# One float32 product for the sums of the filter stage, in place of two of reduced precision

## The chip, the cores and the metric

The program runs on one core of a Trainium2 chip. The time is that of one execution on the device, in microseconds (us). Engines are named as the profile names them: PE is TensorE's products and PEld its weight loads, DVE is VectorE, ACT ScalarE, POOL GpSimd, SP SyncE. A program line such as L2736 is a line of the kernel before.

## What is computed

The whole program is four blocks of a graph network with a feed-forward part after each, over 3125 nodes of 256 features and 53125 edges. The change lies in the third graph part. There each edge makes a filter of its 20 attributes, multiplies it with the features of the node at its far end, and the messages are summed over the edges of equal `row`:

```python
def _L2_gnn_ref(x, rbf, Wf1, bf1, Wf2, bf2, ..., ei):
    row, col = (ei[0], ei[1])
    filt = jax.nn.silu(rbf @ Wf1 + bf1) @ Wf2 + bf2
    msg = x[col] * filt
    agg = jax.ops.segment_sum(msg, row, num_segments=x.shape[0])
    ...
```

All arrays are float32.

## The kernel before

Edges lie sorted by `row` and are padded to 26 chunks of 16 tiles, 128 edges in a tile: 416 tiles. `filter_stage` (L2594) makes for every tile the sums of its messages over equal nodes: each edge gets the sum over all edges of its tile that have its node, and a later stage (`merge_stage`) picks and joins them. The stage begins and ends with a barrier of all engines.

Four tiles are a round (`m`, 104 of them; the program calls their number `QUADS`), and a round has two halves `v` of two tiles. The order on every engine is written out by hand, eight rounds (two chunks) to a loop body, and engines meet at semaphores alone.

- GpSimd gathers the far ends' rows from memory, one indirect DMA per tile (L2686), into `far`, which holds two chunks. For each chunk it waits once until the chunk's buffer is free (`chunk_free`).
- SyncE loads the edges of a chunk and sends the chunk's keys (the nodes, turned by TensorE at L2716 and kept by ScalarE) to memory and back, so that each partition has all of them (`keys`, L2661 to L2664).
- TensorE, in each round (`body`, L2752): the filter product of the first half (`filt`, L2723, float32, two products for each tile), half of the hidden layer of the next round (`hidden`, L2709), the sums of the first half of the round before (`total`, L2736), the other half of the hidden layer, the filter product of the second half, four transposes of attributes for the round after the next (`turn_rbf`, L2700), and the sums of the second half of the round before.
- ScalarE, in the same order: the hidden layer's activation (L2791), the copy of the sums to `out` (`take`, L2808), the bias laid into the bank of the next filter product (`relay_bias`, L2795), and the copy of the turned attributes (L2785). `relay_bias` of a half waits until VectorE has read the filter from that bank (`msg_ready`), and `filt` of the next round waits for the bias (`bias_laid`).
- VectorE, in each round: four comparisons that make `same`, a matrix of 128 by 128 for each tile with a one where two edges have the same node (L2894). Before it overwrites `same`, it waits until the sums of two rounds before are done (`summed`, L2892). Then, for each half: `msg`, the filter times the gathered rows (L2901); `msg_high`, the message rounded to the reduced type fp32r (L2905); `msg_low`, what that leaves, also fp32r (L2907). Once in a chunk it also prepares the attributes of the next chunk (`prepare`).

The sums of a tile are `same` times the messages. `same` has the type fp32r and holds ones and zeros; there are two products, one with `msg_high` and one with `msg_low`, added up in the same bank of PSUM:

```python
pe.wait_ge(low_made, m * 2 + v + 1)

pe.wait_ge(copied, m * 2 + v + 1)
for u in (v * 2, v * 2 + 1):
    for part in (msg_high, msg_low):
        last = nc.tensor.matmul(ps[:, SUMS[v], ...], same[:, qb % 2 * 4 + u, :], part[:, qb % 2 * 4 + u, :],
                                start=(part is msg_high), stop=(part is msg_low))
last.then_inc(summed, 1)
```

Two other stages are named below for their products: L2131 and L2179 lie in the attention stage before (`attend1_stage`), where the sums (L2179) are one product of a float32 `same` and float32 messages of 264 columns.

Of the kernel before, what the change touches and what calls it, by code (L numbers as in the profile page):

```python
# [8 lines left out]
F32R = mybir.dt.float32r  # L9
# [4 lines left out]
ALU = mybir.AluOpType  # L14
AX = mybir.AxisListType.X

P = 128
N = 3125
D = 256
# [2574 lines left out]
def filter_stage(core, name, edge_rows, key_rows, table, wf1, bf1, wf2, bf2, partial):  # L2594
# [7 lines left out]
    with Stage(core, name) as st:  # L2602
        nc, ps = core.nc, core.ps
# [9 lines left out]
        hid = st.sb("hid", [P, 2, KD, 4 * P])  # L2613
        key_t = st.sb("key_t", [CT, 2, P])
        keys = st.sb("keys", [P, 2, CT, P])
        same = st.sb("same", [P, 8, P], F32R)
        msg = st.sb("msg", [P, 8, D])
        msg_high, msg_low = st.sb("msg_high", [P, 8, D], F32R), st.sb("msg_low", [P, 8, D], F32R)
        out = st.sb("out", [P, 2, CT, D + 1])
        loaded = st.sem("loaded")  # L2620
        edge_loaded = [st.sem("edge_loaded0"), st.sem("edge_loaded1")]
# [2 lines left out]
        keys_loaded = [st.sem("keys_loaded0"), st.sem("keys_loaded1")]  # L2624
        sp_passed = st.sem("sp_passed")
        names = ("chain", "weights_split", "indexed", "rbf_turned", "rbf_copied", "hid_ready", "hid_done", "keys_turned", "keys_kept", "keys_written", "filtered", "same_made",
                 "bias_laid", "opened", "msg_ready", "high_made", "low_made", "summed", "copied", "chunk_free", "pool_passed")
        (chain, weights_split, indexed, rbf_turned, rbf_copied, hid_ready, hid_done, keys_turned, keys_kept, keys_written, filtered, same_made,
         bias_laid, opened, msg_ready, high_made, low_made, summed, copied, chunk_free, pool_passed) = map(st.sem, names)
        RBF, HIDB, KEYS, FILT, SUMS = 0, (1, 2), 3, (4, 5), (6, 7)  # L2630
        PAIRS = CHUNKS // 2
        QUADS = CHUNKS * 4
# [8 lines left out]
        def within(m):  # L2641

            return not isinstance(m, int) or 0 <= m < QUADS

        with st.block() as block:
# [44 lines left out]
            @block.tensor  # L2690
            def _(pe):
                ident = core.c("ident")

                def turn_rbf(m, qb):

                    if not within(m):
                        return
                    pe.wait_ge(rbf_copied, m + 1)
                    for u in range(4):
                        last = nc.tensor.transpose(ps[0:NG4, RBF, u * P:(u + 1) * P], parts[:, qb // 4 % 2, qb % 4 * 4 + u].rearrange("p a b g -> p (a b g)"), ident)  # L2700
                    last.then_inc(rbf_turned, 1)

                def hidden(m, qb, k):
                    if not within(m):
                        return
                    pe.wait_ge(rbf_copied, m + 2)

                    pe.wait_ge(hid_done, m * 2 + k + 1)
                    nc.tensor.matmul(ps[:, HIDB[k], :], w1_sb[:, k * P:(k + 1) * P], rbf_t[:, qb % 2, :], start=True, stop=True).then_inc(hid_ready, 1)  # L2709

                def turn_keys(c, q):

                    pe.wait_ge(indexed, c + 1)
                    if not isinstance(c, int) or c >= 1:
                        pe.wait_ge(keys_kept, c)
                    nc.tensor.transpose(ps[0:CT, KEYS, 0:P], edge[:, q, :, NG], ident).then_inc(keys_turned, 1)  # L2716

                def filt(m, qb, v):
                    pe.wait_ge(hid_done, m * 2 + 2 + 2)
                    pe.wait_ge(bias_laid, m * 2 + v + 1)  # L2720
                    for u in (v * 2, v * 2 + 1):
                        for k in range(KD):
                            last = nc.tensor.matmul(ps[:, FILT[v], u % 2 * D:(u % 2 + 1) * D], hid[:, qb % 2, k, u * P:(u + 1) * P], w2_sb[:, k, :],  # L2723
                                                    start=False, stop=(k == KD - 1), skip_group_check=True)
                    last.then_inc(filtered, 1)

                def total(m, qb, v):
                    if not within(m):
                        return
                    pe.wait_ge(same_made, m * 4 + 4)  # L2730
                    pe.wait_ge(low_made, m * 2 + v + 1)

                    pe.wait_ge(copied, m * 2 + v + 1)
                    for u in (v * 2, v * 2 + 1):
                        for part in (msg_high, msg_low):
                            last = nc.tensor.matmul(ps[:, SUMS[v], u % 2 * D:(u % 2 + 1) * D], same[:, qb % 2 * 4 + u, :], part[:, qb % 2 * 4 + u, :],  # L2736
                                                    start=(part is msg_high), stop=(part is msg_low))
                    last.then_inc(summed, 1)

                pe.wait_ge(loaded, 112)  # L2740
                for bank in FILT:

                    last = nc.tensor.matmul(ps[:, bank, :], core.c("ident"), w2_sb[:].rearrange("p k d -> p (k d)"), start=True, stop=True)
                last.then_inc(opened, 1)
                pe.wait_ge(weights_split, 1)
                turn_keys(0, 0)
                turn_rbf(0, 0)
                for k in range(KD):
                    hidden(0, 0, k)
                turn_rbf(1, 1)  # L2750

                def body(i):  # L2752
                    for qb in range(8):
                        m = i * 8 + qb
                        filt(m, qb, 0)
                        hidden(m + 1, qb + 1, 0)
                        total(m - 1, qb - 1, 0)
                        hidden(m + 1, qb + 1, 1)
                        filt(m, qb, 1)
                        if qb % 4 == 2 and within(m + 2):  # L2760

                            pe.wait_ge(indexed, i * 2 + qb // 4 + 2)
                        turn_rbf(m + 2, qb + 2)
                        total(m - 1, qb - 1, 1)
                        if qb % 4 == 1 and within(m + 4):
                            turn_keys(i * 2 + qb // 4 + 1, 1 - qb // 4)

                passes(pe, body)
                for v in range(2):
                    total(QUADS - 1, 7, v)  # L2770
# [86 lines left out]
            def _(dve):  # L2857
# [4 lines left out]
                raw, to, low = w1_raw, w1_sb, low_part[0:NG4, 0:1]  # L2862
# [22 lines left out]
                def body(i):  # L2885
                    for qb in range(8):
                        m, q, b = i * 8 + qb, qb // 4, qb % 4
                        if b == 0:
                            dve.wait_ge(keys_loaded[q], i * 16 + 16)
                        if not isinstance(m, int) or m >= 2:  # L2890

                            dve.wait_ge(summed, m * 2 - 2)  # L2892
                        for u in range(4):
                            nc.vector.tensor_scalar(same[:, qb % 2 * 4 + u, :], keys[:, q, b * 4 + u, :], edge[:, q, b * 4 + u, NG:NG + 1], None,  # L2894
                                                    ALU.is_equal).then_inc(same_made, 1)
                        gathered[qb].wait(dve, i * 64 + 64)
                        for v in range(2):
                            at = b * 4 + v * 2
                            to = slice(qb % 2 * 4 + v * 2, qb % 2 * 4 + v * 2 + 2)
                            dve.wait_ge(filtered, m * 2 + v + 1)  # L2900
                            nc.vector.tensor_tensor(msg[:, to, :], ps[:, FILT[v], :].rearrange("p (u d) -> p u d", u=2),  # L2901
                                                    far[:, q, at:at + 2, :], ALU.mult).then_inc(msg_ready, 1)

                            dve.wait_ge(msg_ready, m * 2 + v + 1)
                            nc.vector.tensor_copy(msg_high[:, to, :], msg[:, to, :]).then_inc(high_made, 1)  # L2905
                            dve.wait_ge(high_made, m * 2 + v + 1)
                            nc.vector.tensor_tensor(msg_low[:, to, :], msg[:, to, :], msg_high[:, to, :], ALU.subtract).then_inc(low_made, 1)  # L2907
                        if b == 0:

                            dve.wait_ge(stored[q], i * 16 + 16)  # L2910
                            ch.add(nc.vector.tensor_copy(out[:, q, :, D], edge[:, q, :, NG]))
                            if within(m + 4):
                                prepare(1 - q, i + q)
                        if b == 3:

                            dve.wait_ge(msg_ready, m * 2 + 2)
                            ch.settle()
                            dve.sem_inc(chunk_free, 1)

                passes(dve, body, lambda: ch.loop(PAIRS - 2, 2 + 2 * PER))  # L2920


# [797 lines left out]
```

## Time and profile before

| | us |
|---|---|
| median of 3 runs | 4626.98 (4626.78 to 4627.13) |
| the profiled execution | 4623.37 |
| its span, first to last instruction | 4621.3 |
| filter stage in it: first filter product to last sums | 2338.3 to 2917.0 |

| whole program | busy us | share of the span |
|---|---|---|
| PE | 3647.8 | 79% |
| PEld | 2911.3 | 63% |
| DVE | 2878.9 | 62% |
| ACT | 1704.7 | 37% |
| POOL | 2497.9 | 54% |

Times in the rows below count from the start of the span. The records of a product are those that the chip executes; one product of the program can leave two records. Products are pipelined and their ends are modelled: the busy time of PE is no measure of its peak, and the distance between two starts tells more than the length of one record. A wait is put down to the instruction that released it last.

### The profile page before, as it was taken

To read this page: it belongs to the slowest core of one execution; us is meant where nothing else is said; L and a number is where in the kernel's file an instruction comes from. 1 tells how busy PE (TensorE), PEld (TensorE's weight loads), DVE (VectorE), ACT (ScalarE), POOL (GpSimd) and SP (SyncE) were. 2 spreads that over 40 slices of the span, in tenths; PEclk is the share of its full clock that TensorE was granted. 3 is DMA by queue.
4 is the path that set the end of the run, shared out by engine and by line. 5 is a ranking of instruction groups with operands and counts; after the bars stand their busy time and mean duration, and the time that the engine had idled before them with its cause. 6 is when DMAs were issued, how large, how long until landed. Compare 5 with 4: busy or idle time off the path is not lost. (4 is left out here: it accounts for less than half of the span.)

```text
span 4621.3 us, 75385 instructions
## 1 busy us (share of the span) xinstructions
PE 3647.8 (79%) x20890; PEld 2911.3 (63%) x20890; DVE 2878.9 (62%) x6113; ACT 1704.7 (37%) x3823; POOL 2497.9 (54%) x2542
## 2 busy tenths in 40 slices
PE   5889479869999999527079999479999767777288
PEld 4666357657778888325068888357777656665165
DVE  8987477459889998541178888433333445555753
ACT  3667223203333333112057777243333323333132
POOL 0887657567777777365767777300000177776300
PEclk6555679989999999658589999789999878888589
DMA  5456546179999999445178888410000157776400
GB/s 82 150 183 204 150 141 201 61 234 321 327 331 335 332 337 334 120 111 161 39 205 245 247 246 252 136 65 1 0 0 0 51 163 211 211 210 198 119 14 28
DMA packets 651937, 780.55 MB, mean 169 GB/s; under 512 B 151619, under 2 KB 574259, under 8 KB 648020
## 3 DMA queue, kind: packets, MB, share of 16 engines
q1 hardware_dynamic: 363470, 293.98, 22.2%
q0 software_dynamic: 117920, 308.04, 21.9%
q10 hardware_dynamic: 170374, 176.38, 12.7%
q8 instruction: 90, 1.47, 0.1%
q14 instruction: 83, 0.68, 0.0%
HBM read 510.33 MB, written 272.14 MB: 169 GB/s over the span
## 5 line engine op out<-in xcount | busy, mean ns | idle before, releaser
L1525 POOL DMA_INDIRECT by_dst<-dst_row,place x416 | 457.7, 1100 | 165.3 <-issue 103.5
L2686 POOL DMA_INDIRECT fl_far<-x_table,fl_index x416 | 444.5, 1069 | 150.6 <-issue 126.5
L2097 POOL DMA_INDIRECT a_far<-kv_table,a_index x416 | 440.4, 1059 | 143.8 <-issue 120.9
L2418 POOL DMA_INDIRECT a_far<-src_table,a_index x416 | 415.5, 999 | 131.9 <-issue 118.3
L2723 PE MATMUL ps<-fl_w,fl_hid 128*128 128x256 f32 x1664 | 397.3, 381 | 14.8 <-ACT ps L2795 14.2
L3519 POOL DMA_INDIRECT starts<-p_out,p_at x25 | 24.4, 975 | 706.7 <-issue 705.2
L2131 PE MATMUL ps<-a_w,a_edge_t 128*128 128x256 f32 x1664 | 394.9, 380 | 0.0
L2723 PEld LDWEIGHTS ps<-fl_w,fl_hid 128*128 128x128 f32 x1664 | 308.8, 190 | 58.3 <-issue 19.0
L2131 PEld LDWEIGHTS ps<-a_w,a_edge_t 128*128 128x128 f32 x1664 | 301.0, 191 | 32.6
L1152 ACT ACTIVATE f_hid<-ps,f_bn 128x320 f32<-128x320 f32 x320 | 197.6, 618 | 328.2 <-PE ps L1106 328.2
L1193 DVE SCALAR_TENSOR_TENSOR x_sb<-ps,f_cw,x_sb 128x256 f32 x200 | 96.8, 484 | 344.3 <-PE ps L1117 344.3
L2267 DVE TENSOR_TENSOR a_far<-ps,a_far 128x1024 f32<-128x1024 f32 x208 | 253.8, 1220 | 64.7 <-PE ps L2131 59.8
L2232 ACT COPY a_out<-ps 128x528 f32<-128x528 f32 x208 | 125.1, 602 | 401.7 <-PE ps L2179 401.7
L2472 PE MATMUL ps<-a_msg,a_same 128*128 128x264 f32 x832 | 257.6, 456 | 18.3 <-ACT a_msg L2501 15.5
L1554 POOL DMA_INDIRECT by_src<-a_src_row,a_src_row_place_now x208 | 215.3, 1035 | 79.5 <-issue 39.9
L2142 PE MATMUL ps<-xn_sb,a_spread 128*128 128x256 f32 x832 | 221.4, 388 | 33.0 <-issue 32.5
L2179 PE MATMUL ps<-a_msg,a_same 128*128 128x264 f32 x832 | 232.5, 404 | 11.2 <-ACT a_msg L2221 7.2
L2511 ACT COPY a_out<-ps 128x528 f32<-128x528 f32 x208 | 125.0, 601 | 280.7 <-PE ps L2472 280.5
L2472 PEld LDWEIGHTS ps<-a_msg,a_same 128*128 128x128 f32 x832 | 173.3, 222 | 51.2 <-issue 17.9
L2142 PEld LDWEIGHTS ps<-xn_sb,a_spread 128*128 128x128 f32 x832 | 149.7, 189 | 77.1 <-issue 57.6
L1525 POOL DMA_INDIRECT by_src<-src_row,place x160 | 162.0, 1013 | 66.8 <-issue 43.9
L2179 PEld LDWEIGHTS ps<-a_msg,a_same 128*128 128x128 f32 x832 | 160.9, 198 | 43.7 <-ACT a_out L2232 7.2
(569 smaller groups left out, 9336.3 us busy)
## 6 DMA issues: line engine op xcount, KB each, us to landing
partial<-a_out ACTq DMA_DIRECT2D x208, 546.0 KB
a_edge<-by_dst SPq DMA_DIRECT2D x104, 516.0 KB
partial_f<-fl_out ACTq DMA_DIRECT2D x26, 2056.0 KB
dst_row<-in_edge_attr SPq DMA_DIRECT2D x52, 1024.0 KB
xn_sb<-q_table SPq DMA_DIRECT2D x416, 128.0 KB
fl_keys<-key_rows SPq DMA_DIRECT2D x26, 1024.0 KB
a_keys<-local_rows SPq DMA_DIRECT2D x104, 128.0 KB
m_far<-kv_table SPq DMA_DIRECT2D x15, 640.0 KB, 8.9
```

Source lines behind the costliest of these rows:

```text
L1152: nc.scalar.activation(hid[:, e % 2, layer, m, half * HALF:(half + 1) * HALF], ps[:, n % 4, 0:HALF], ACT.Relu, bias=bn[:, layer, 2, e * KD ...
L1525: self.nc.gpsimd.indirect_dma_start(out=self.table, out_offset=bass.IndirectOffsetOnAxis(ap=self.place[:, n:n + 1], axis=0), in_=self.row[ ...
L1554: self.nc.gpsimd.indirect_dma_start(out=self.table, out_offset=bass.IndirectOffsetOnAxis(ap=self.place_now[:, k, t:t + 1], axis=0), in_=se ...
L2097: gathered[b % 4].count(nc.gpsimd.indirect_dma_start(out=far[:, b, u, :], out_offset=None, in_=kv_table, in_offset=bass.IndirectOffsetOnAx ...
L2131: last = nc.tensor.matmul(ps[:, PROJ[v], t * D:(t + 1) * D], edge_t[:, v, t, k, :], w_sb[:, k, :], start=(k == 0), stop=(k == KD - 1))
L2142: last = nc.tensor.matmul(ps[:, NEAR[v], t * D:(t + 1) * D], spread[:, b % 2, v * 2 + t, :], near[:, b % 4, v * 2 + t, :], start=True, sto ...
L2179: last = nc.tensor.matmul(ps[:, 6 + t, 0:SEG], same[:, s, v * 2 + t, :], msg[:, s % 2, v * 2 + t, :], start=True, stop=True)
L2267: nc.vector.tensor_tensor(kv, e, kv, ALU.add).then_inc(added, 1)
L2418: gathered[b].count(nc.gpsimd.indirect_dma_start(out=far[:, b, u, :], out_offset=None, in_=src_table, in_offset=bass.IndirectOffsetOnAxis( ...
L2472: last = nc.tensor.matmul(ps[:, SUMS[v] + t, 0:SEG], same[:, s, v * 2 + t, :], msg[:, s % 2, v * 2 + t, :], start=True, stop=True)
L2686: gathered[q * 4 + t // 4].count(nc.gpsimd.indirect_dma_start(out=far[:, q, t, :], out_offset=None, in_=table, in_offset=bass.IndirectOffs ...
L2723: last = nc.tensor.matmul(ps[:, FILT[v], u % 2 * D:(u % 2 + 1) * D], hid[:, qb % 2, k, u * P:(u + 1) * P], w2_sb[:, k, :], start=False, st ...
```

## The change

The messages stay as they are, in float32. `same` becomes float32. The rounded high part and the rest are no longer made, and one float32 product for each tile sums the messages. `total` waits for the message itself. Nothing else is moved; the orders on all engines stay as they are written.

```diff
-        same = st.sb("same", [P, 8, P], F32R)
+        same = st.sb("same", [P, 8, P])
         msg = st.sb("msg", [P, 8, D])
-        msg_high, msg_low = st.sb("msg_high", [P, 8, D], F32R), st.sb("msg_low", [P, 8, D], F32R)
...
                     pe.wait_ge(same_made, m * 4 + 4)
-                    pe.wait_ge(low_made, m * 2 + v + 1)
-
+                    pe.wait_ge(msg_ready, m * 2 + v + 1)
                     pe.wait_ge(copied, m * 2 + v + 1)
                     for u in (v * 2, v * 2 + 1):
-                        for part in (msg_high, msg_low):
-                            last = nc.tensor.matmul(ps[:, SUMS[v], u % 2 * D:(u % 2 + 1) * D], same[:, qb % 2 * 4 + u, :], part[:, qb % 2 * 4 + u, :],
-                                                    start=(part is msg_high), stop=(part is msg_low))
+                        last = nc.tensor.matmul(ps[:, SUMS[v], u % 2 * D:(u % 2 + 1) * D], same[:, qb % 2 * 4 + u, :], msg[:, qb % 2 * 4 + u, :], start=True, stop=True)
                     last.then_inc(summed, 1)
...
                             nc.vector.tensor_tensor(msg[:, to, :], ps[:, FILT[v], :].rearrange("p (u d) -> p u d", u=2),
                                                     far[:, q, at:at + 2, :], ALU.mult).then_inc(msg_ready, 1)
-
-                            dve.wait_ge(msg_ready, m * 2 + v + 1)
-                            nc.vector.tensor_copy(msg_high[:, to, :], msg[:, to, :]).then_inc(high_made, 1)
-                            dve.wait_ge(high_made, m * 2 + v + 1)
-                            nc.vector.tensor_tensor(msg_low[:, to, :], msg[:, to, :], msg_high[:, to, :], ALU.subtract).then_inc(low_made, 1)
```

The semaphores `high_made` and `low_made` go with them.

## Rows read from the trace of the kernel before

**Rows 1.** Stretches: us, busy of each engine (instructions), PE's granted clock, DMA share, GB/s.

```profile
2400.00:2900.00 500.00, 489.16 (x2743) 432.47 (x2742) 437.49 (x1017) 352.90 (x658) 389.05 (x365) 1.00 0.86 246
2331.00:2918.00 587.00, 567.36 (x3148) 498.75 (x3147) 503.47 (x1171) 407.05 (x755) 444.52 (x416) 0.99 0.83 237
```

**Rows 2.** Groups by shape, 2331 to 2918: count | busy us, mean ns | idle before, releasers.

```profile
L2686 POOL DMA_INDIRECT fl_far<-x_table,fl_index x416 | 444.5, 1069 | 150.6 <-issue 126.5 <-DVEq L2880 24.1
L2723 PE MATMUL ps<-fl_w,fl_hid 128*128 128x256 f32 x1664 | 397.3, 381 | 14.8 <-ACT ps L2795 14.2 <-ACT fl_hid L2791 0.5
L2723 PEld LDWEIGHTS ps<-fl_w,fl_hid 128*128 128x128 f32 x1664 | 308.8, 190 | 58.3 <-issue 19.0 <-ACT fl_hid L2791 0.9
L2907 DVE TENSOR_TENSOR fl_msg_low<-fl_msg,fl_msg_high 128x512 fp32r<-128x512 f32 x208 | 148.1, 712 | 7.2
...
L2795 ACT COPY ps<-fl_b 128x512 f32<-128x512 f32 x208 | 124.0, 596 | 74.5 <-DVE fl_msg L2901 55.9 <-PE ps L2743 18.5
...
L2905 DVE CAST fl_msg_high<-fl_msg 128x512 fp32r<-128x512 f32 x208 | 95.0, 457 | 7.2
L2894 DVE TENSOR_SCALAR fl_same<-fl_keys,fl_edge 128x128 fp32r<-128x128 f32 x416 | 94.1, 303 | 29.1 <-DMA fl_keys<-key_rows 19.7 <-DVE fl_parts L2878 5.7 <-PE ps L2736 3.1
L2736 PEld LDWEIGHTS ps<-fl_msg_high,fl_same 128*128 128x128 f32 x416 | 78.9, 190 | 4.2 <-issue 1.4
```

**Rows 3.** Waits, 2330 to 2918: who <- for whom: us in total, times, longest.

```profile
DVE fl_same L2894 <- DMA fl_keys<-key_rows: 19.7, 12, 7.2
...
DVE fl_msg L2901 <- DMA fl_far<-x_table,fl_index: 17.6, 9, 3.4
...
PE ps L2723 <- ACT ps L2795: 14.2, 15, 2.5
...
DVE fl_same L2894 <- PE ps L2736: 3.1, 2, 1.6
...
PE ps L2736 <- DVE fl_msg_low L2907: 1.1, 1, 1.1
```

**Rows 4.** L2723's durations (min/median/max ns), then PE's timeline: start, length, [idle before].

```profile
L2723 PE MATMUL ps<-fl_w,fl_hid x1664: 377/379/796, 2338.3 to 2913.6; 128*128 128x256 f32 x185
...
2599.86 0.40 PE L2709 MATMUL ps<-fl_rbf_t,fl_w 80*128 80x512 f32 x1
...
2602.75 1.89 PE L2723 MATMUL ps<-fl_w,fl_hid 128*128 128x256 f32 x8
...
2604.71 0.28 PE L2736 MATMUL ps<-fl_msg_high,fl_same 128*128 128x256 f32 x1
2604.83 0.29 PE L2736 MATMUL ps<-fl_msg_low,fl_same 128*128 128x256 f32 x1
2604.96 0.28 PE L2736 MATMUL ps<-fl_msg_high,fl_same 128*128 128x256 f32 x1
2605.07 0.29 PE L2736 MATMUL ps<-fl_msg_low,fl_same 128*128 128x256 f32 x1
2605.20 0.40 PE L2709 MATMUL ps<-fl_rbf_t,fl_w 80*128 80x512 f32 x1
```

**Rows 5.** The other stage's float32 sums: group, then PE's timeline from 1300 on.

```profile
L2179 PE MATMUL ps<-a_msg,a_same 128*128 128x264 f32 x832 | 232.5, 404 | 11.2 <-ACT a_msg L2221 7.2
...
1304.82 1.05 PE L2179 MATMUL ps<-a_msg,a_same 128*128 128x264 f32 x4
1305.71 0.60 PE L2120 MATMUL ps<-const_sb,a_edge 128*128 128x128 f32 x4
```

**Rows 6.** Timeline of the end of the filter stage.

```profile
2911.41 0.87 DVE L2894 TENSOR_SCALAR fl_same<-fl_keys,fl_edge 128x128 fp32r<-128x128 f32 x4
...
2914.27 0.68 DVE L2901 TENSOR_TENSOR fl_msg<-ps,fl_far 128x512 f32<-128x512 f32 x1
...
2915.45 0.69 DVE L2907 TENSOR_TENSOR fl_msg_low<-fl_msg,fl_msg_high 128x512 fp32r<-128x512 f32 x1
...
2916.68 0.28 PE L2736 MATMUL ps<-fl_msg_low,fl_same 128*128 128x256 f32 x1
```

More of the change, by code:

```diff
@@ L2626, in filter_stage @@
         names = ("chain", "weights_split", "indexed", "rbf_turned", "rbf_copied", "hid_ready", "hid_done", "keys_turned", "keys_kept", "keys_written", "filtered", "same_made",
-                 "bias_laid", "opened", "msg_ready", "high_made", "low_made", "summed", "copied", "chunk_free", "pool_passed")
+                 "bias_laid", "opened", "msg_ready", "summed", "copied", "chunk_free", "pool_passed")
         (chain, weights_split, indexed, rbf_turned, rbf_copied, hid_ready, hid_done, keys_turned, keys_kept, keys_written, filtered, same_made,
-         bias_laid, opened, msg_ready, high_made, low_made, summed, copied, chunk_free, pool_passed) = map(st.sem, names)
+         bias_laid, opened, msg_ready, summed, copied, chunk_free, pool_passed) = map(st.sem, names)
         RBF, HIDB, KEYS, FILT, SUMS = 0, (1, 2), 3, (4, 5), (6, 7)
```

## The prediction

> **What bounds the kernel now.** I read the table of stretches first. In the filter stage TensorE is busy for 489 of 500 us at a granted clock of 1.00, its upper level of 2.4 GHz [rows 1]. VectorE, from which the change takes work, is busy for 87% of the same stretch. Busy time of TensorE is modelled and overlapping, so it needs a second reading: the groups of the stage say what it does [rows 2], the waits how often it stood still [rows 3], and the timeline how far apart its products start [rows 4].
>
> One round of TensorE (four tiles of 128 edges) holds 16 records of the filter product (L2723), two of the hidden product (L2709), eight of the sums (L2736), four transposes (L2700), and every fourth round a turn of keys. From one L2709 to the same place in the next round it is 2605.20 - 2599.86 = 5.34 us [rows 4], and 104 rounds of that are 555 us. In all that time TensorE waited for VectorE's or ScalarE's products for 14.2 us in 15 places, each time for the bias that ScalarE lays (L2795), and once for 1.1 us [rows 3]. So work that TensorE gets longer is paid almost in full, and what VectorE gets shorter can pay back no more than those waits.
>
> There is a second chain nearly as long. GpSimd issues the 416 gathers one behind the other: 444.5 us busy and 126.5 us of issue, with no other wait after the first [rows 2]. That is 571 us, or 4 x (1.069 + 0.304) = 5.49 us for each round, a little more than TensorE's 5.34. TensorE therefore keeps catching up with the gathers: VectorE waits for gathered rows (17.6 us in 9 places), ScalarE for VectorE's message, and TensorE for the bias [rows 3].
>
> **What the change takes from VectorE.** 208 casts (L2905) of 0.457 us and 208 subtractions (L2907) of 0.712 us [rows 2], 243 us in all, 2.3 us of each round. They lie beside TensorE's work; by themselves they are worth nothing. Making `same` in float32 leaves the instruction as it is (303 ns, [rows 2]); even if it became 100 ns longer, VectorE would lose 0.4 us of the 2.3 it wins per round, so I cost it at nothing. The semaphores `high_made` and `low_made` go with the casts.
>
> **What the change does to TensorE.** Before, each of 416 tiles has two products of reduced precision (fp32r), one record each: 832 records. Their starts at 2604.71, 2604.83, 2604.96 and 2605.07, with the next instruction at 2605.20, give 0.49 / 4 = 0.122 us a record [rows 4]. Afterwards each tile has one float32 product. The kernel already has this form twice. L2723 multiplies float32 by float32 with 256 columns and leaves 1664 records for 832 products, two each [rows 2]. L2179 sums the messages of another stage with a float32 `same` in just this way, at 264 columns, and leaves 832 records for 416 tiles [rows 5]. So I expect 832 records again, with as many weight loads as before, and only their spacing changes.
>
> The price of one such record has no row of its own. Below, it is the reduced record's 0.122; above, it is that of the 264-column sums, (1305.71 - 1304.82) / 4 = 0.222 [rows 5]. The nearest row is L2723, of the same 256 columns and type: eight records last 1.89 us and the middle one of all lasts 0.379, so they start (1.89 - 0.379) / 7 = 0.216 apart [rows 4]. I take 0.216. Each record then costs 0.094 us more, and 832 of them +78 us. A round becomes 5.34 + 8 x 0.094 = 6.09 us.
>
> The Trainium skill, "FP8 and Floating Point Precision", section TensorE Precision Notes, counts four passes for a true float32 product. With a pass at the reduced record's price that makes two passes more per tile, an estimate of 416 x 2 x 0.122 = 101 us, and a time near 4714. The trace shows two records of 0.216 for such a product, 0.43 us in place of four passes' 0.49, and the row decides.
>
> **What is given back.** With 6.09 us a round TensorE is slower than the gathers' 5.49, and after the first rounds the gathers run ahead by 0.6 us a round until GpSimd has to wait for a free buffer. VectorE has 2.3 us more room in each round, so the preparation of the next chunk and the wait for keys (19.7 us in 12 places, [rows 3]) no longer reach TensorE through the bias. The 15 waits of 14.2 us are to go; each of them also lets TensorE's pipeline run dry, 0.379 - 0.216 = 0.16 us, so 16.6 us are there to win. The first waits, in which the stage fills, I leave in place, and take 14 us as given back. Bounds: nothing, and all of 16.6.
>
> At the end, VectorE's last message is followed by a cast, a subtraction and four reduced records: from 2914.27 to 2916.96 [rows 6]. The cast and subtraction (1.2 us) go, four records become 0.4 us longer, and the sums of the half before now hold TensorE longer too. I cost the end at nothing; it is under 1 us either way.
>
> **The wait that becomes the next one.** `total` now waits for `msg_ready` where it waited for `low_made`, more than a microsecond earlier, and it comes a round later, so it is not late. VectorE may overwrite `same` and `msg` only when the sums of two rounds before are done (`summed`). That wait, 3.1 us in 2 places now [rows 3], will come in most rounds, because VectorE is ahead and those sums end with TensorE's round. Behind it on VectorE stand four `same` (0.87 us, [rows 6]) and the message; meanwhile TensorE needs 4 x 0.216 = 0.86 us for its next filter half, so the message is asked for when it can start. The bias is laid 0.68 + 0.60 us later [rows 2, 6], some 2.2 us into a round of 6.09, and is wanted at the start of the next. There are more than 3 us of slack: no cost.
>
> The sum: +78 - 14 = +64 us. The profiled execution took 4623.4 us (span 4621.3), so this execution would have taken 4687. The median of the runs stands 3.6 us above it, at 4627.0, and the forecast for the runs is 4627 + 64 = **4691 us**. A difference under 0.2%, 9 us, I call no change.
>
> **The rivals.**
>
> *The waits stay.* If the 15 waits come from something that does not get faster, such as the keys' way through memory and back once a chunk, nothing is given back: 4627 + 78 = 4705. For it speaks that 12 waits for keys fall on 26 chunks; against it that a chunk gets 4 x 0.75 = 3 us longer, more than most of these waits, and that VectorE has room to absorb them.
>
> *Weight loads set TensorE's pace.* Their number does not change, 832 before and after, so the added column time would lie under them. TensorE's pace would be as before, the gathers' 571 us would still set the stage, and the time would be 4626, within no change. The stage would become no slower as long as a float32 record cost less than 0.122 + 16.6 / 832 = 0.142 us. If in addition the gathers fell to the 0.999 us that most of them take (416 x 0.07 = 29 us less), TensorE's waits would end too and the time would be 4627 - 17 = 4610, faster. Against it: L2723's float32 records have the same loads of 190 ns as L2736's, and yet start 0.216 and not 0.122 apart [rows 2, 4].
>
> The Trainium skill, "Perfetto Trace Analysis", section Identifying the Most-Contended Engine, asks to judge TensorE by the share of weight loads and not by the busy time of products. By that share, 432 of 500 us, TensorE would have 13.5% of room, an estimate of 0.135 x 578 = 78 us, enough to hide all that is added. The spacing of the rows says that this room is not there for float32 records.
>
> *A float32 sum is more than two records.* If the chip split it into four of 0.216, TensorE would have 416 x 2 x 0.216 = 180 us more on top: 4871. The two existing forms, with two records each, speak against it.
>
> **How the numbers follow.** The forecast has a chance of 0.84. That the waits stay has 0.12, that loads set the pace 0.03 (0.02 of it with the gathers as they are, 0.01 with shorter ones), that there are four records 0.01. Slower by over 0.2% is 0.84 + 0.12 + 0.01 = 0.97, no change 0.02, faster 0.01. The range starts where all 16.6 us come back and a record is 0.003 us cheaper than I read it (4627 + 78 - 16.6 - 2.5, about 4685) and ends where no wait goes, 4706. The case of cheap loads and that of four records lie outside.
>
> **What would show it.** In the profile afterwards L2905 and L2907 are gone; the sums are 832 float32 records of about 0.38 us, in groups of four that start 0.216 apart; a round takes 6.1 us; TensorE hardly waits for L2795; VectorE is busy for some 40% of the stage and waits for the sums; GpSimd waits for a free chunk and no longer issues without a pause; the stage ends some 64 us later, and all that follows is shifted by as much. The prediction is wrong if the records start closer than 0.2 us, if TensorE's waits in the stage stay above 10 us, or if a new wait of TensorE for VectorE or ScalarE appears in each round.

## The result and the profile after

The change made the kernel slower, as forecast: 4688.5 us (4684.7 to 4694.1, 4 runs) against 4626.9, a ratio of 1.0133 with a 95% interval of 1.0118 to 1.0147. The forecast was 4691. The profiled execution took 4684.7 us, its span 4682.9, which is 61.6 more than before. The filter stage, from its first filter product to the end of its last sums, took 637.1 us (2338.9 to 2975.9) in place of 578.7 (2338.3 to 2917.0): 58.4 of the 61.6 lie in it. Of the other 3.2, 0.6 lie ahead of it and the rest behind; no row read here says why.

The table of stretches (columns as in [rows 1]) shows TensorE without a gap for 500 us, at the clock's upper level as before, and VectorE at 43% in place of 87%:

```profile
2400.00:2900.00 500.00, 500.00 (x2473) 433.95 (x2472) 217.13 (x591) 331.70 (x595) 330.49 (x330) 1.00 0.76 224
```

In the table of groups, cast and subtraction are gone. The sums are 832 float32 records with 832 weight loads, and TensorE's filter products, which had waited 14.2 us for the bias [rows 2], wait for nothing but 0.5 us at the start:

```profile
L2685 POOL DMA_INDIRECT fl_far<-x_table,fl_index x416 | 416.9, 1002 | 226.7 <-issue 122.4 <-DVEq L2876 104.2
L2722 PE MATMUL ps<-fl_w,fl_hid 128*128 128x256 f32 x1664 | 395.2, 380 | 0.5 <-ACT fl_hid L2787 0.5
...
L2733 PE MATMUL ps<-fl_msg,fl_same 128*128 128x256 f32 x832 | 213.6, 379 | 0.0
L2733 PEld LDWEIGHTS ps<-fl_msg,fl_same 128*128 128x128 f32 x832 | 150.0, 190 | 18.4 <-issue 0.3
L2897 DVE TENSOR_TENSOR fl_msg<-ps,fl_far 128x512 f32<-128x512 f32 x208 | 143.7, 691 | 300.1 <-PE ps L2722 294.2 <-DMA fl_far<-x_table,fl_index 6.0
...
L2890 DVE TENSOR_SCALAR fl_same<-fl_keys,fl_edge 128x128 f32<-128x128 f32 x416 | 93.6, 301 | 62.1 <-PE ps L2733 48.3 <-DMA fl_keys<-key_rows 7.7 <-DVE fl_parts L2874 5.8
```

TensorE's timeline of one round, start and length:

```profile
2602.28 1.89 PE L2722 MATMUL ps<-fl_w,fl_hid 128*128 128x256 f32 x8
...
2604.23 1.03 PE L2733 MATMUL ps<-fl_msg,fl_same 128*128 128x256 f32 x4
...
2608.37 1.89 PE L2722 MATMUL ps<-fl_w,fl_hid 128*128 128x256 f32 x8
```

Four records of the sums last 1.03 us and one 0.379, so they start (1.03 - 0.379) / 3 = 0.217 us apart. A round takes 2608.37 - 2602.28 = 6.09 us, where it took 5.34 [rows 4].

The waits show where the room went. VectorE now waits for TensorE's filter products, and in 77 places for the sums that guard `same`. GpSimd, which had issued gathers without a pause, waits for a free chunk (its 104.2 us include the 24.0 at the start):

```profile
DVE fl_msg L2897 <- PE ps L2722: 294.2, 180, 2.4
...
POOL fl_far L2685 <- DVEq L2876: 104.2, 23, 24.0
...
DVE fl_same L2890 <- PE ps L2733: 48.3, 77, 0.8
...
DVE fl_same L2890 <- DMA fl_keys<-key_rows: 7.7, 2, 6.6
DVE fl_msg L2897 <- DMA fl_far<-x_table,fl_index: 6.0, 3, 2.5
```

### The profile page after: what moved, and what is told of

Same layout as the page of the kernel before. It is cut to its first block and busy times, and to the rows that moved or that the text cites. A ratio compares the mean times of both kernels' runs of the same rounds, so it can differ in the third digit from the quotient of the medians.

```text
span 4682.9 us, 74881 instructions
## 1 busy us (share of the span) xinstructions
PE 3716.6 (79%) x20805; PEld 2984.3 (64%) x20890; DVE 2654.0 (57%) x5697; ACT 1720.1 (37%) x3823; POOL 2469.1 (53%) x2542
## 5 line engine op out<-in xcount | busy, mean ns | idle before, releaser
L2685 POOL DMA_INDIRECT fl_far<-x_table,fl_index x416 | 416.9, 1002 | 226.7 <-issue 122.4
L2722 PEld LDWEIGHTS ps<-fl_w,fl_hid 128*128 128x128 f32 x1664 | 314.9, 191 | 48.3 <-ACT fl_hid L2787 0.9
L2897 DVE TENSOR_TENSOR fl_msg<-ps,fl_far 128x512 f32<-128x512 f32 x208 | 143.7, 691 | 300.1 <-PE ps L2722 294.2
L2733 PE MATMUL ps<-fl_msg,fl_same 128*128 128x256 f32 x832 | 213.6, 379 | 0.0
L2472 PEld LDWEIGHTS ps<-a_msg,a_same 128*128 128x128 f32 x832 | 177.4, 227 | 56.4 <-issue 21.6
```

Of the source, the lines that this page charges most:

```text
L2472: last = nc.tensor.matmul(ps[:, SUMS[v] + t, 0:SEG], same[:, s, v * 2 + t, :], msg[:, s % 2, v * 2 + t, :], start=True, stop=True)
L2685: gathered[q * 4 + t // 4].count(nc.gpsimd.indirect_dma_start(out=far[:, q, t, :], out_offset=None, in_=table, in_offset=bass.IndirectOffs ...
```

## The experiments

Two questions were open: what made TensorE wait before the change, the gathers (theory G) or VectorE's own work (theory V), and what a float32 record costs, its columns (C) or its loads (L). The sets ran on several chips, on which the kernel before had medians of 4635 to 4648 us; so ratios are against the kernel before of the same set, and where an expectation counts from 4627 us, the ratio says what the run makes of it. "Stage" is the time from the first filter product to the end of the last sums in the one execution that was profiled; of the kernel before, two profiles on two chips differ by 4.7 us in it.

| run | stage, us | PE waits in its filter products, us | ratio to before (95%) |
|---|---|---|---|
| before | 578.7 | 14.8 | |
| the change | 637.1 | 0.5 | 1.0133 (1.0118 to 1.0147) |
| VectorE's work kept | 639.3 | 2.4 | 1.0123 (1.0109 to 1.0137) |
| VectorE relieved alone | 570.2 | 9.3 | 0.9964 (0.9951 to 0.9978) |
| one rounded product | 561.1 | 37.4 | 0.9957 (0.9944 to 0.9969) |
| before, half the gathers | 561.0 | 1.5 | 0.9963 (0.9952 to 0.9975) |
| the change, half the columns | 564.9 | 9.9 | 0.9961 (0.9949 to 0.9974) |
| one rounded product, half the gathers | 528.4 | 15.8 | 0.9894 (0.9873 to 0.9916) |
| the change, half the gathers | 636.8 | 0.6 | 1.0127 (1.0110 to 1.0144) |
| one rounded product, early keys | 556.2 | 30.5 | 0.9908 (0.9891 to 0.9924) |
| the same, half the gathers | 509.4 | 0.8 | 0.9819 (0.9802 to 0.9835) |
| before, again | 583.4 | 16.8 | 1.0001 (0.9992 to 1.0011) |
| the change, again | 638.0 | 0.5 | 1.0112 (1.0095 to 1.0129) |

**VectorE's work kept.** To the change, cast and subtraction are added again, and TensorE waits for them as before (the edit is shown against the change):

```diff
+                            dve.wait_ge(msg_ready, m * 2 + v + 1)
+                            nc.vector.tensor_copy(msg_high[:, to, :], msg[:, to, :]).then_inc(high_made, 1)
+                            dve.wait_ge(high_made, m * 2 + v + 1)
+                            nc.vector.tensor_tensor(msg_low[:, to, :], msg[:, to, :], msg_high[:, to, :], ALU.subtract).then_inc(low_made, 1)
...
-                    pe.wait_ge(msg_ready, m * 2 + v + 1)
+                    pe.wait_ge(low_made, m * 2 + v + 1)
```

> The change with VectorE's 208 casts and 208 subtractions kept (made and awaited as before, read by nothing); the sums are the one float32 product. If the gathers set TensorE's pace before and TensorE now outlasts them (theory G), VectorE's 5.2 us of work still fits into a round of 6.1 us: TensorE keeps waiting for next to nothing (under 3 us in the stage), a time of 4689 +- 5 us as with the change. If it was VectorE's work that held TensorE up (theory V), the waits for the bias come back, 14 to 20 us: 4703 to 4709.

It came out at 4693.4 us, with these groups:

```profile
L2686 POOL DMA_INDIRECT fl_far<-x_table,fl_index x416 | 436.9, 1050 | 210.9 <-issue 123.6 <-DVEq L2877 87.4
L2723 PE MATMUL ps<-fl_w,fl_hid 128*128 128x256 f32 x1664 | 395.7, 381 | 2.4 <-ACT fl_hid L2788 1.4 <-ACT ps L2792 1.0
...
L2734 PE MATMUL ps<-fl_msg,fl_same 128*128 128x256 f32 x832 | 213.8, 379 | 0.3 <-DVE fl_msg_low L2903 0.3
```

TensorE waits 1.0 us for the bias, with all of VectorE's work in place; theory V's 14 to 20 us did not come back. So a longer round of TensorE is enough to end the waits, and VectorE need not be relieved for it. Whether VectorE's work has a share in them while the round is short, this run cannot show.

**Before, half the gathers.** The kernel before, with gathers for every second tile (the ones laid at the start, and the counts that VectorE waits for, are not shown):

```diff
-                        for t in range(CT):
+                        for t in range(0, CT, 2):
```

> The kernel before with every second gather left out (208 in place of 416; the other rows are ones laid once at the start, under the wait for the weights). VectorE and TensorE do what they did. Theory G: GpSimd needs 285 us for what took 571, VectorE waits for no gathered rows, TensorE's 15 waits for the bias shrink to under 5 us in all, and the time is 4627 - 14 = 4613 (4608 to 4618). Theory V: VectorE is as busy as before, the waits stay within 3 us of 14, and the time is 4622 to 4628.

```profile
L2723 PE MATMUL ps<-fl_w,fl_hid 128*128 128x256 f32 x1664 | 395.7, 381 | 1.5 <-ACT ps L2795 0.8 <-ACT fl_hid L2791 0.5
...
L2686 POOL DMA_INDIRECT fl_far<-x_table,fl_index x208 | 230.1, 1106 | 337.8 <-DVEq L2881 280.7 <-issue 57.1
```

With TensorE and VectorE untouched, the waits for the bias fall from 14.2 to 0.8 us and the stage from 578.7 to 561.0. The median was 4619.0, a ratio of 0.9963, which is 17 us less; counted from 4627 it is 4610, within the 4608 to 4618 expected for G. This is the direct evidence for the gathers: 17.7 us of the stage go with half of them, and that is about all there was to give back. It does not tell by which way: VectorE's waits for keys became shorter too (after the first none is longer than 1.3 us in the timeline, where one of 2.8 had been), so late gathers and late keys are not parted by it.

**The change, half the gathers.** The same edit on the change, as a control.

> The change with every second gather left out. Theory G: TensorE outlasts the gathers anyway, so nothing follows: the stage stays at 637 +- 3 us and the time 55 to 62 us above the kernel before. If the gathers' traffic (DMA share 0.76 of the stage) still slowed TensorE's or VectorE's access, the stage would be shorter by 5 us or more.

The stage stayed (636.8 us), and so did the time (57.5 us above the kernel before). After the change the gathers no longer matter.

**VectorE relieved alone.** In the change, `msg` is written rounded, and two products read it; `same` is fp32r as before:

```diff
+        same = st.sb("same", [P, 8, P], F32R)
+        msg = st.sb("msg", [P, 8, D], F32R)
...
+                        for part in range(2):
+                            last = nc.tensor.matmul(..., same[:, qb % 2 * 4 + u, :], msg[:, qb % 2 * 4 + u, :], start=(part == 0), stop=(part == 1))
```

> TensorE as before (two fp32r products for each tile), VectorE relieved: it writes the message rounded to fp32r once, and both products read it, so the rest that the rounding leaves is left out and the sums are doubled. TensorE's round is 5.34 us as before, sums 0.122 us apart. Theory V: TensorE's waits go, 4627 - 18 = 4609. Theory G: only what the gathers allow; if one still takes 1.07 us, GpSimd's 571 us set the stage and the time is 4620 to 4627; if one takes the 1.00 us that the change's profile shows, 416 x 1.306 = 543 us, TensorE sets the pace and the time is 4609 too.

```profile
L2685 POOL DMA_INDIRECT fl_far<-x_table,fl_index x416 | 424.9, 1021 | 158.3 <-issue 131.4 <-DVEq L2877 26.9
L2722 PE MATMUL ps<-fl_w,fl_hid 128*128 128x256 f32 x1664 | 397.5, 382 | 9.3 <-ACT ps L2792 8.7 <-ACT fl_hid L2788 0.6
```

The ratio is 0.9964, 17 us less and as much as fewer gathers won. Counted from 4627 that is 4610, the 4609 that both theories allow for, so the time does not part them. The stage is 8.5 us shorter than in the first profile of the kernel before, half of what fewer gathers won, but that profile is from another chip. GpSimd hardly waited (26.9 us, 24 of them at the start): its chain was 424.9 + 131.4 = 556 us in place of 571, with 1.021 us a gather in place of 1.069. So VectorE's work does count by itself. The gathers are one way. Keys are another: of TensorE's 7 remaining waits for the bias (8.7 us), 6 (5.3 us) come some 2.3 us behind a wait of VectorE for keys.

**One rounded product.** As the last run, with one product for each tile. The rest that the rounding leaves is left out, so the sums have the reduced precision of fp32r.

> One fp32r product for each tile of messages that VectorE writes rounded; the rest that the rounding leaves is left out. TensorE loses 416 records of 0.122 us, its round falls to 4.85 us, below the gathers'. Theory G: GpSimd sets the stage, 543 to 571 us and some 11 around them, so 4627 - 25 to 4627: 4602 to 4627, with gathers without a pause and TensorE waiting for the bias more than before. If nothing but TensorE set the pace: 4627 - 51 - 18 = 4558.

```profile
L2685 POOL DMA_INDIRECT fl_far<-x_table,fl_index x416 | 424.4, 1020 | 152.0 <-issue 128.1 <-DVEq L2876 24.0
L2722 PE MATMUL ps<-fl_w,fl_hid 128*128 128x256 f32 x1664 | 405.7, 387 | 37.4 <-ACT ps L2791 36.6 <-ACT fl_hid L2787 0.5
...
L2733 PE MATMUL ps<-fl_msg,fl_same 128*128 128x256 f32 x416 | 92.7, 305 | 0.5 <-ACT fl_out L2804 0.5
```

TensorE lost 51 us of records, and the stage became only 9 us shorter than with both products; 28 us more went into waits for the bias. GpSimd issued without a pause, 424.4 + 128.1 = 552 us. The time, 4618.2 us (4607 when counted from 4627), lies in the range of theory G and far from the 4558 that TensorE alone would have given.

**The change, half the columns.** The float32 sums of 128 of the 256 columns; the others are left out:

```diff
-                        last = nc.tensor.matmul(ps[:, SUMS[v], u % 2 * D:(u % 2 + 1) * D], same[...], msg[:, qb % 2 * 4 + u, :], start=True, stop=True)
+                        last = nc.tensor.matmul(ps[:, SUMS[v], u % 2 * D:u % 2 * D + P], same[...], msg[:, qb % 2 * 4 + u, 0:P], start=True, stop=True)
```

> The change with the float32 sums of 128 of the 256 columns only; the other half of each tile's sums is left out (their bank is filled once at the start). Still 832 records and 832 weight loads. If a record's price is its columns (theory C), the records start 0.108 to 0.122 us apart, TensorE's round falls from 6.1 to 5.25 to 5.35 us, the stage to 550 to 570 us (with the gathers as the next limit), and the time lies 10 to 30 us below the kernel before. If the weight loads or the second record of a float32 product have a price of their own (theory L), the distance stays near 0.216 and the time 55 to 62 us above the kernel before.

Its group of the sums:

```profile
L2733 PE MATMUL ps<-fl_msg,fl_same 128*128 128x128 f32 x832 | 127.0, 275 | 0.3 <-ACT fl_out L2804 0.3
```

TensorE's timeline around four of them:

```profile
2602.68 0.61 PE L2733 MATMUL ps<-fl_msg,fl_same 128*128 128x128 f32 x4
2603.12 1.89 PE L2722 MATMUL ps<-fl_w,fl_hid 128*128 128x256 f32 x8
```

The records start (0.61 - 0.275) / 3 = 0.112 us apart, 52% of 0.217, with the same 832 loads. All but a few per cent of the price is the columns'. The stage, 564.9 us, fell to the gathers' limit (GpSimd issued without a pause again), and the time with it. Theory L falls.

**One rounded product, half the gathers.**

> The third run (one fp32r product of rounded messages) with every second gather left out, the other rows being ones. In that run TensorE waited 36.6 us for the bias, and VectorE 88.8 us for keys and 33.7 us for gathered rows. If the gathers were its limit (theory G), the waits shrink to under 10 us and the stage falls from 561 to 512 to 525 us: 50 to 65 us below the kernel before. If the way of the keys through memory was (theory K), the stage stays at 550 to 565 us and the time 10 to 25 us below.

The stage fell from 561.1 to 528.4 us, which is most of the way to theory G's 512 to 525, but 15.8 us of waits stayed where under 10 were expected. The time was 53 us below the kernel before, within theory G's 50 to 65. In the stage both theories miss: the gathers held up most of it, something else the rest.

**Early keys.** In the run with one rounded product and in the one with half of its gathers as well, TensorE turns the next chunk's keys, and ScalarE keeps them, earlier (the same move in ScalarE's order is not shown). By the traces TensorE's part comes 2.6 us and ScalarE's 3.1 us sooner, so it is some 3 us and not the round or 4 us of the expectations:

```diff
                         total(m - 1, qb - 1, 0)
+                        if qb % 4 == 1 and within(m + 4):
+                            turn_keys(i * 2 + qb // 4 + 1, 1 - qb // 4)
                         hidden(m + 1, qb + 1, 1)
...
                         total(m - 1, qb - 1, 1)
-                        if qb % 4 == 1 and within(m + 4):
-                            turn_keys(i * 2 + qb // 4 + 1, 1 - qb // 4)
```

> The sixth run (one fp32r product, half of the gathers) with the same earlier keys. If the 15.8 us for which TensorE still waited there come from the keys, they fall to under 5 us and the stage from 528 to 512 to 518 us, 55 to 68 us below the kernel before. If they come from something else that VectorE does once a chunk (the preparation of the next chunk), the stage stays at 525 to 530 us.

```profile
L2722 PE MATMUL ps<-fl_w,fl_hid 128*128 128x256 f32 x1664 | 395.5, 380 | 0.8 <-ACT fl_hid L2787 0.5
...
L2891 DVE TENSOR_SCALAR fl_same<-fl_keys,fl_edge 128x128 fp32r<-128x128 f32 x416 | 92.2, 290 | 64.0 <-DMA fl_keys<-key_rows 54.1 <-DVE fl_parts L2875 6.5 <-PE ps L2733 2.9
```

TensorE's waits are gone and the stage is 509.4 us: the rest was the keys' way through memory. VectorE still waits 54.1 us for keys, but no longer so late that TensorE feels it. The time was 82 us below the kernel before, more than the 55 to 68 us expected.

> The third run (one fp32r product of rounded messages, all gathers) with the keys of the next chunk turned and kept about a round earlier (some 4 us). The gathers need 424 + 128 = 552 us without a pause, so they stay the limit (theory G): VectorE's wait for keys falls from 88.8 us to under 30, but the stage only from 561 to 553 to 559 us, and the time is 18 to 30 us below the kernel before. If the keys were the limit of the third run (theory K), TensorE's wait for the bias falls from 36.6 us to under 15 and the stage to 530 to 545 us.

```profile
L2685 POOL DMA_INDIRECT fl_far<-x_table,fl_index x416 | 423.5, 1018 | 150.5 <-issue 126.4 <-DVEq L2876 24.0
L2722 PE MATMUL ps<-fl_w,fl_hid 128*128 128x256 f32 x1664 | 407.6, 389 | 30.5 <-ACT ps L2791 29.1 <-ACT fl_hid L2787 1.4
...
L2890 DVE TENSOR_SCALAR fl_same<-fl_keys,fl_edge 128x128 fp32r<-128x128 f32 x416 | 93.8, 309 | 53.0 <-DMA fl_keys<-key_rows 38.6 <-DVE fl_parts L2874 5.4 <-PE ps L2733 4.8
```

With all gathers the earlier keys win 5 us of the stage (556.2), as theory G has it: 423.5 + 126.4 = 550 us of gathers without a pause are left as the limit. The wait for keys fell less than expected (38.6 us, not under 30), and TensorE's for the bias, 29.1 us, stayed far above theory K's 15. This is the fastest of the kernels that gather everything, 0.9908 of the kernel before (0.9891 to 0.9924), at the price of rounded messages. Its gain in time, 43 us, is larger than the 22 us that its stage is shorter than the stage of [rows 1]; on that chip the kernel before took 4648 us, and no profile of it was taken there.

**Both kernels again.** To see where such differences lie, both were profiled once more, on one chip.

> The kernel before, unchanged, for a second profile: its median was 4627 us in the first set and 4635 to 4648 in the later ones, on other chips. If the filter stage makes the difference, because gathers take longer there and set its pace (theory G), the stage takes 582 to 600 us where it took 579, with TensorE's waits for the bias above 20 us. If the difference lies elsewhere, the stage takes 576 to 581 us and the rest of the span is longer.

> The change, unchanged, on the same chip. Its stage is set by TensorE alone, so theory G expects 637 +- 2 us and waits under 3 us, whatever the gathers take; the time lies 50 to 62 us above the kernel before.

Before took 583.4 us in the stage, 4.7 more than the first time, and the rest of its span was 7 us longer; neither expectation holds alone. The gathers took no longer than the first time [rows 2], as the group shows:

```profile
L2686 POOL DMA_INDIRECT fl_far<-x_table,fl_index x416 | 445.2, 1070 | 153.5 <-issue 126.4 <-DVEq L2880 27.1
```

But VectorE waited more for keys, 35.1 us in 20 places where it had been 19.7 in 12 [rows 3]. From its waits:

```profile
DVE fl_same L2894 <- DMA fl_keys<-key_rows: 35.1, 20, 8.0
...
PE ps L2723 <- ACT ps L2795: 15.8, 20, 2.2
```

How keys that come late hold TensorE up, a stretch of the timeline of that profile shows. After VectorE's wait come the rounding of two halves (2.2 us), the preparation of the next chunk (2 us, L2873 to L2878) and the next round's `same`, and then the message that the bias waits for:

```profile
2511.46 0.89 DVE L2894 TENSOR_SCALAR fl_same<-fl_keys,fl_edge 128x128 fp32r<-128x128 f32 x4 [2.13 <-DMA fl_keys<-key_rows]
...
2517.84 0.91 DVE L2894 TENSOR_SCALAR fl_same<-fl_keys,fl_edge 128x128 fp32r<-128x128 f32 x4 [0.25 <-DVE fl_parts L2878]
2518.67 0.68 DVE L2901 TENSOR_TENSOR fl_msg<-ps,fl_far 128x512 f32<-128x512 f32 x1
2519.38 0.59 ACT L2795 COPY ps<-fl_b 128x512 f32<-128x512 f32 x1 [1.67 <-DVE fl_msg L2901]
...
2520.12 1.10 PE L2723 MATMUL ps<-fl_w,fl_hid 128*128 128x256 f32 x4 [0.73 <-ACT ps L2795]
```

Of TensorE's 20 waits in this profile, 14 (9.4 us) come so, 8.6 to 9.0 us behind a wait of VectorE for keys, and 4 (5.2 us) right behind a wait of VectorE for gathered rows. In the first profile it was the other way round: 8 of 15 (9.2 us) right behind gathered rows, 4 (3.3 us) behind keys.

The change took 638.0 us in the stage, as expected, and 1.0112 of the time of before (1.0095 to 1.0129).

## Why the prediction was right

**The product's price** was right: 832 records, two for each product, 0.217 us apart where 0.216 was taken, a round of 6.09 us as worked out, so +78 us for 104 rounds. Half the columns nearly halve that distance, so it is the columns and not the weight loads. The Trainium skill's four passes ("FP8 and Floating Point Precision", TensorE Precision Notes) at the price of a reduced record would have given 4714 us. The product took 2 x 0.217 = 0.434 us and not 4 x 0.122 = 0.49: the price put on a pass was too high, and how many passes lie in the two records no run here shows.

**What is given back** was right in kind and mis-sized: 14 us were taken, with 16.6 as the most; the profiles show 78 - 58.4 = 19.6, beyond that bound. The run with half the gathers, in which TensorE hardly waits, is 17.7 us shorter in the stage, where the prediction has 14.2 us of waits and 2.4 us of refilling (an estimate). The wait of 1.1 us for the last subtraction [rows 3], which the prediction cost at nothing, went as well; the remaining microsecond stands in no row. The run again gives 78 - (638.0 - 583.4) = 23 us, because its kernel before took 4.7 us longer in the stage. Of these, 1.6 us are more waiting for the bias, in five more places; the rest stands in no row read here. So the chip matters for where the time falls: the change cost 62 us on the first one, from whose 4627 us the forecast counts, and 53 us on that of the last runs. The range begins 58 us above the kernel before; on the second chip the same price would have fallen short of it.

**The cause of those waits** was right in the main. Taking away half of the gathers wins 17.7 us in the kernel before and nothing in the changed one. The prediction names the gathers first and counts on the wait for keys to stop reaching TensorE as well. Of the waits for the bias, the first profile of the kernel before gives the gathers 9.2 of 14.2 us and the keys 3.3, the second one 5.2 of 15.8 us and 9.4. No run brings only the keys earlier in the kernel before, so the keys' share is read from timelines and not shown by an experiment. Where TensorE is the longer chain, as in the change, VectorE's relief is worth nothing (1.0123 with its work kept, 1.0133 without, intervals overlapping). That it is worth nothing by itself, as the prediction says, is false in the kernel before: 17 us of time and 8.5 us of stage, through shorter gathers and, as far as the timelines tell, because the rounding stands between late keys and the bias.

**The wait that was to come next** came without a cost: 48.3 us of VectorE's time for the sums, in 77 places, and none of TensorE's.

**The rivals.** That the waits stay (4705) fell with the profile. That weight loads set the pace (4626) fell with the spacing: TensorE had no gap in 500 us, while its load share was 434 of 500. The rule of the Trainium skill that TensorE's room is to be judged by that share, or by the arithmetic done against the peak, and not by busy time ("Perfetto Trace Analysis", Identifying the Most-Contended Engine), misleads in this stage as far as the share goes: there was no room, with loads at 87%. The other measure was not worked out. That a product leaves more than two records fell with the count.

## What to carry to other kernels

Before trading vector work for TensorE work, look at which chain the stage waits for, and price the products by the distance between starts in a full row of the same type and width, never by busy time. Two chains of nearly equal length (here 571 us of gathers and 555 of TensorE's rounds) make each look innocent in its own waits; shortening one wins only their small difference, and lengthening one costs all but that. To see which of two sets the pace, halve one of them and leave the rest alone, and look at what else the halving relieves (here the keys). Follow single waits back in the timeline too: the sums of waits did not tell that some came from the gathers and some from the keys.

## What the runs showed of the hardware beyond that

GpSimd takes longer over some gathers while VectorE makes the rounded part and the rest. With the change and these two kept, 416 gathers take 436.9 us (1.050 each); without them 416.9 (1.002). With half of the gathers it is 1.106 us with VectorE's work, in the kernel before, and 1.003 us in the change. These means hide the form of it. From the views of the tile `far` of the runs with the work kept and of the change (ns, shortest/median/longest):

```profile
L2686 POOL DMA_INDIRECT fl_far<-x_table,fl_index x416: 992/999/1587, 2342.6 to 2965.3; - x139
```

```profile
L2685 POOL DMA_INDIRECT fl_far<-x_table,fl_index x416: 993/998/1250, 2335.7 to 2954.3; - x139
```

The median is the same to 1 ns, and the longest takes 0.59 us more than it in place of 0.25. So many gathers are not touched at all, and others are held up by far more than the 0.05 us of the mean. The Trainium skill, "SBUF — State Buffer", section SBUF: two separate sides, says that GpSimd cannot write the descriptors of its DMAs while VectorE runs an instruction that uses two ports, which a float32 copy within SBUF does, because the two engines lock each other out of a shared port pair. The direction agrees; which of VectorE's instructions does it was not tried. It is not these two alone: with two products of the rounded messages, without cast and subtraction, the mean is 1.021 us and the longest gather 1.64.
